# A decoder layer in one launch: the first projection by token halves, and block scales and low halves of the feed-forward moved between stages and engines

**Trace summary.** How to read it: one execution, slowest core, us unless ns; L and a number is a source line. 1 busy time by engine, 2 the same in 40 slices (tenths; PEclk the granted TensorE clock), 3 DMA queues, 4 the chain that set the end, 5 groups by cost and what they waited for, 6 DMA issues and landing times. The chain is left out here.

```text
span 1630.3 us, 33623 instructions
## 1 busy us (share of the span) xinstructions
PE 1441.0 (88%) x13927; PEld 902.8 (55%) x13927; DVE 1318.9 (81%) x1893; ACT 808.5 (50%) x1322; POOL 317.3 (19%) x281
## 2 busy tenths in 40 slices
PE   5787899999999999999999996868888887997577
PEld 3555556656666666666566563334544566664233
DVE  5697987987987987987987886288889876776995
ACT  3565564554555555655655642067766745221221
POOL 2011220220220220220230221035334332121000
PEclk9999999999999999999999998979999999999798
DMA  5111311311211210220210200120111113000000
GB/s 179 46 33 39 108 38 37 104 40 45 94 50 35 93 58 27 90 65 17 93 56 17 79 23 19 33 60 20 48 34 45 34 55 120 0 0 0 6 20 26
DMA packets 82350, 80.96 MB, mean 50 GB/s; under 512 B 15728, under 2 KB 63600, under 8 KB 82224
## 3 DMA queue, kind: packets, MB, share of 16 engines
q1 hardware_dynamic: 72768, 54.29, 11.0%
q0 software_dynamic: 9312, 24.66, 4.9%
q10 hardware_dynamic: 144, 0.16, 0.0%
HBM read 66.45 MB, written 12.65 MB: 49 GB/s over the span
## 5 line engine op out<-in xcount | busy, mean ns | idle before, releaser
L724 PE MATMUL OB<-o,aT 128*128 128x512 f16 x1536 | 339.9, 382 | 11.7 <-DVE o L507 11.7
L724 PEld LDWEIGHTS OB<-o,aT 128*128 128x128 f16 x1536 | 150.3, 98 | 197.1 <-issue 12.8
L724 PE MATMUL PJ<-w,XT 128*128 128x128 f16 x3072 | 185.9, 221 | 6.2 <-ACT lk_swap L378 6.2
L724 PEld LDWEIGHTS PJ<-w,XT 128*128 128x128 f16 x3072 | 180.6, 99 | 15.5 <-ACT lk_swap L378 8.7
L724 PE MATMUL PJ<-XT,w 128*128 128x512 f16 x768 | 172.9, 382 | 1.3 <-ACT lv L378 0.7
L378 ACT ACTIVATE lv<-PJ 128x512 f16<-128x512 f32 x64 | 38.2, 597 | 198.4 <-PE PJ L724 198.4
L367 POOL DMA_DIRECT2D scratch<-unit x22 | 12.7, 583 | 572.1 <-DVE unit L617 572.1
L724 PEld LDWEIGHTS PJ<-XT,w 128*128 128x128 f16 x768 | 73.7, 98 | 86.9 <-issue 4.0
L2035 PE MATMUL f_YB<-wd_ffn,f_hT 128*128 128x512 f16 (+1 forms) x264 | 69.2, 428 | 23.3 <-DVE f_hT L1948 23.3
L1120 POOL TENSOR_TENSOR x_qs<-x_qs,x_qsum 128x1024 f32<-128x1024 f32 x32 | 60.9, 1902 | 146.6 <-DVE x_qsum L1195 146.6
L659 DVE TENSOR_REDUCE k_raw<-s_sb 128x16 f32<-128x1024 f32 x32 | 39.0, 1220 | 51.4 <-ACT s_sb L469 51.4
(11 more groups left out here) (263 smaller groups left out, 3049.1 us busy)
## 6 DMA issues: line engine op xcount, KB each, us to landing
w_raw<-w_q SPq DMA_DIRECT2D x32, 256.0 KB, 2.7
w_raw<-w_lv SPq DMA_DIRECT2D x32, 256.0 KB, 3.7
o_raw<-w_o SPq DMA_DIRECT2D x8, 1024.0 KB, 5.8
o_raw<-w_lo SPq DMA_DIRECT2D x8, 1024.0 KB, 9.0
scratch<-unit POOLq DMA_DIRECT2D x20, 256.0 KB, 2.7
p_down<-scratch_d SPq DMA_DIRECT2D x4, 688.0 KB, 7.1
X<-x SPq DMA_DIRECT2D x8, 256.0 KB, 4.9
kv_raw<-w_k SPq DMA_DIRECT2D x8, 256.0 KB, 4.3
```

The lines of the kernel that those rows point to most:

```text
L724: last = nc.tensor.matmul(out, lhs(a), rhs(b), start=(n == 0), stop=(n == 3 * len(pairs) - 1))
```

**Starting point.**

| What | Value |
|---|---|
| Time, median of 3 runs | 1631.99 us (1627.57 to 1633.78) |
| Time of the profiled execution | 1632.21 us |
| Its span | 1630.3 us |
| Busy: TensorE, VectorE, ScalarE, GpSimd | 88%, 81%, 50%, 19% |
| First X tile read by VectorE | at 4.09 us |
| Statistics of all eight X tiles end | at 10.52 us |
| First transposes of X start | at 12.60 us |
| LQ product starts, key product starts | at 26.96 us, at 33.84 us |
| First half of the feed-forward, distance between tiles | 15.31 us |
| Last gate and up work ends on VectorE, second half starts | at 1500.3 us |
| Second half, distance between tiles on VectorE | 13.11 us |
| TensorE busy in 1500 to 1522 us, granted clock | 0.09 us, 0.54 |
| TensorE busy in 1522 to 1560 us, granted clock | 30.29 us, 0.82 |
| TensorE busy in 1592 to 1631 us, granted clock | 28.25 us, 0.89 |
| Last X tile of the output written by VectorE | at 1627.42 us |

**Task.**

```python
# attention: xn = layernorm(x);  lq = xn @ w_lq;  lk = lq @ w_lk;  then rope, softmax, w_o, w_lo
def _fp8_block_qdq(v):                       # blocks of 16 along the last axis
    s = jnp.maximum(jnp.max(jnp.abs(vb), axis=-1, keepdims=True) / 448.0, 1e-08)
    return ((vb / s).astype(jnp.float8_e4m3fn).astype(jnp.float32) * s).reshape(*lead, C)
def _quant_act(x2d, reorder_index, select_num):          # select_num = 128
    g = jnp.maximum(jnp.max(jnp.abs(x2d)) / (448.0 * 6.0), 1e-08)
    xr = (x2d / g)[:, reorder_index]
    normal, outl = xr[:, :n], xr[:, n:]
    q1 = _fp8_block_qdq(outl)
    q2 = _fp8_block_qdq(outl - q1)
    return (jnp.concatenate([_fp8_block_qdq(normal), q1, q2], axis=1), g)
A, g = _quant_act(x2, ri_in, SELECT)         # x2: 1024 x 512
h = silu(A @ Wg.T * g) * (A @ Wu.T * g)      # h: 1024 x 1376
Am, gm = _quant_act(h, ri_mid, SELECT)       # gm needs the largest |h| of all tokens
y = Am @ Wd.T * gm
```

**Patch.** The statistics of X are made for tiles 0 to 3 and then for 4 to 7; the transposes use four PSUM banks and two buffers of normalised tiles in place of two and one; the LQ product of the first 512 tokens is issued ahead of the wait for the last low halves. In the feed-forward the scales and reciprocals of a tile's blocks are made one tile later in the first half, without the floor that depends on the overall maximum; the floor is applied in the second half. There, scaling writes to a buffer of its own, the exponent step is gone and ScalarE makes the rounding constant by Abs and Relu, and TensorE makes the low half as a product of hq with the identity minus the high half; ScalarE copies it. The down product has two PSUM banks and puts the passes with the low half last. In the diff, "..." stands for lines left out.

```diff
-        xn = s_sb[:, :, :].rearrange("p a b -> p (a b)").rearrange("p (a b) -> p a b", a=2)
+        xn = [s_sb[:, :, :].rearrange("p a b -> p (a b)").rearrange("p (a b) -> p a b", a=2),
+              q_raw[:, :].rearrange("p (a b) -> p a b", a=2)]
...
+        def xt_bank(u):
+            return wide(TB[u % 4]) if u % 4 < 2 else PJ[u % 2][:, :].rearrange("p (k n) -> p k n", k=2)
...
+            for half in range(2):
+                act.wait_ge(var_ready, half + 1)
+                nc.scalar.activation(rs[:, 4 * half:4 * half + 4], rs[:, 4 * half:4 * half + 4], ACT.Sqrt)\
+                    .then_inc(root_ready, 1)
+                for u in range(4 * half, 4 * half + 4):
+                    if u == 3:
+                        act.wait_ge(wlq_loaded, 16)
+                        hi_of(wlq[:, 0], wlq_raw[:, :]).then_inc(wlq_hi, 1)
+                    act.wait_ge(xt_psum, u + 1)
+                    hi_of(xt_part(0, u), xt_bank(u), 1.0).then_inc(xt_hi, 1)
...
-            ins = layernorm_stats(dve, own, nc, X, st, mv, rs, x_loaded)
-            ins.then_inc(var_ready, 1)
-            dve.wait_ge(root_ready, 1)
-            own.link(nc.vector.reciprocal(rs[:, :], rs[:, :]))
+            def half_stats(half):
+                tiles = range(4 * half, 4 * half + 4)
+                for t in tiles:
+                    dve.wait_ge(x_loaded[t], 16)
+                    own.mark(layernorm_tile(nc, X, st, t))
+                own.wait()
+                for t in tiles:
+                    own.mark(nc.vector.bn_aggr(mv[:, t, :], st[:, t, :]))
+                own.wait()
+                nc.vector.tensor_scalar(rs[:, 4 * half:4 * half + 4], mv[:, 4 * half:4 * half + 4, 1], EPS, None, ALU.add)\
+                    .then_inc(var_ready, 1)
+
+            def half_root(half):
+                dve.wait_ge(root_ready, half + 1)
+                own.link(nc.vector.reciprocal(rs[:, 4 * half:4 * half + 4], rs[:, 4 * half:4 * half + 4]))
+
+            def normed(j):
+                if j >= 2:
+                    dve.wait_ge(xt_psum, 2 * j - 2)
+                for t in (2 * j, 2 * j + 1):
+                    nc.vector.tensor_scalar(xn[j % 2][:, t % 2, :], X[:, t, :], mv[:, t, 0:1], rs[:, t:t + 1],
+                                            ALU.subtract, ALU.mult).then_inc(xn_ready, 1)
+
             def xt_low(u):
                 dve.wait_ge(xt_hi, u + 1)
-                lo_of(xt_part(1, u), wide(TB[u % 2]), xt_part(0, u), 1.0).then_inc(xt_lo, 1)
-
-            for j in range(NT // 2):
-                if j >= 1:
-                    dve.wait_ge(xt_psum, 2 * j)
-                for t in (2 * j, 2 * j + 1):
-                    nc.vector.tensor_scalar(xn[:, t % 2, :], X[:, t, :], mv[:, t, 0:1], rs[:, t:t + 1],
-                                            ALU.subtract, ALU.mult).then_inc(xn_ready, 1)
-                if j >= 1:
-                    xt_low(2 * j - 2)
-                    xt_low(2 * j - 1)
-                if j == 2:
-                    dve.wait_ge(wlq_hi, 1)
-                    lo_of(wlq[:, 1], wlq_raw[:, :], wlq[:, 0], WS).then_inc(wlq_lo, 1)
-            xt_low(NT - 2)
-            xt_low(NT - 1)
+                lo_of(xt_part(1, u), xt_bank(u), xt_part(0, u), 1.0).then_inc(xt_lo, 1)
+
+            half_stats(0)
+            half_root(0)
+            normed(0)
+            normed(1)
+            half_stats(1)
+            xt_low(0)
+            xt_low(1)
+            half_root(1)
+            normed(2)
+            xt_low(2)
+            xt_low(3)
+            normed(3)
+            dve.wait_ge(wlq_hi, 1)
+            lo_of(wlq[:, 1], wlq_raw[:, :], wlq[:, 0], WS).then_inc(wlq_lo, 1)
+            for u in range(4, NT):
+                xt_low(u)
...
-            for j in range(NT // 2):
+            def x_transposes(j):
                 for b in range(2):
-                    if j >= 1:
-                        pe.wait_ge(xt_lo, 2 * j - 1 + b)
-                    cols = wide(TB[b]).rearrange("p k (s r q) -> p k s r q", s=2, q=SEQ)
+                    u = 2 * j + b
+                    if u >= 4:
+                        pe.wait_ge(xt_lo, u - 3)
+                    cols = xt_bank(u).rearrange("p k (s r q) -> p k s r q", s=2, q=SEQ)
                     for r in range(2):
                         pe.wait_ge(xn_ready, 2 * j + r + 1)
                         for c in (2 * b, 2 * b + 1):
                             ins = nc.tensor.transpose(cols[:, c - 2 * b, :, r, :],
-                                                      xn[:, r, c * P:(c + 1) * P], ident)
+                                                      xn[j % 2][:, r, c * P:(c + 1) * P], ident)
                     ins.then_inc(xt_psum, 1)
-            pe.wait_ge(xt_lo, NT)
-            pe.wait_ge(wlq_lo, 1)
-            for c in range(2):
+
+            def lq_half(c):
                 project(OB[c][:, :], [(lambda a, i=i: wlq[:, a, i, :], xt(i, c * HALF, HALF)) for i in range(KT)])\
                     .then_inc(lq_psum, 1)
+
+            for j in range(4):
+                x_transposes(j)
+            pe.wait_ge(wlq_lo, 1)
+            lq_half(0)
+            pe.wait_ge(xt_lo, NT)
+            lq_half(1)
...
+STEP = 2.0 ** 20 - 2.0 ** 10
+LEAST = 1e-37
...
-        h_split = sb("f_h_split", [P, NT, SPLIT])
+        hy = A16[:, :, :, :].rearrange("p a k n -> p (a k n)").bitcast(F32)[:, 0:2 * FF].rearrange("p (o n) -> p o n", o=2)
+        hso = sb("f_hso", [P, 2, SPLIT // QB16])
+        htop = sb("f_htop", [P, NT])
+        minus = sb("f_minus", [P, P], F16)
...
-        YB = ps("f_YB", [P, DM])
+        YB = GA
+        LB = [UA[i][:, :].rearrange("p (i n) -> p i n", i=4) for i in range(2)] + [ps("f_LB", [P, 4, P])]
...
-                nc.scalar.activation(mm[:, t % 2, :], mm[:, t % 2, :], ACT.Relu, scale=R4, bias=m_shift[:, :])\
+                nc.scalar.activation(mm[:, t % 2, :], hy[:, t % 2, :], ACT.Abs, scale=STEP).then_inc(s["m_ready"], 1)
+                act.wait_ge(s["m_ready"], 2 * t + 1)
+                nc.scalar.activation(mm[:, t % 2, :], mm[:, t % 2, :], ACT.Relu, bias=m_shift[:, :])\
                     .then_inc(s["m_ready"], 1)
...
+                for c in range(3):
+                    act.wait_ge(s["lo_full"], t * 3 + c + 1)
+                    for n, w, lo in transposed_parts(c):
+                        ins = copy(hT[0:n, 1, lo:lo + w, :], LB[c][0:n, lo - 4 * c:lo - 4 * c + w, :])
+                    ins.then_inc(s["ht_lo"], 1)
...
+            nc.vector.tensor_scalar(minus[:, :], ident, -1.0, None, ALU.mult).then_inc(s["constants"], 1)
...
+            def tile_scales(t):
+                dve.wait_ge(s["max_ready"], 2 * t + 2)
+                own.mark(nc.vector.tensor_reduce(htop[:, bass.ds(t, 1)], row(hmax[:, bass.ds(t, 1), :]), AX.X, ALU.max))
+                own.link(nc.vector.tensor_scalar(row(hs[:, 0, bass.ds(t, 1), :]), row(hmax[:, bass.ds(t, 1), :]),
+                                                 1 / FP8_MAX, LEAST, ALU.mult, ALU.max))
+                own.link(nc.vector.reciprocal(row(hs[:, 1, bass.ds(t, 1), :]), row(hs[:, 0, bass.ds(t, 1), :])))
+
             def body(t, last):
-                own.enter(PRO, t, BODY)
+                own.enter(PRO, 0, 0) if type(t) is int and t == 0 else own.enter(PRO - 3, t, BODY)
                 if not last:
                     token_ratios(t + 1)
                     token_rounding()
                 hidden(t, 0)
                 hidden(t, 1)
+                if type(t) is not int or t:
+                    tile_scales(t - 1)
...
-            with dve.Fori(0, NT - 1) as t:
+                assert last or own.n == BODY - 3 * (type(t) is int and t == 0), (own.n, BODY)
+
+            body(0, False)
+            with dve.Fori(1, NT - 1) as t:
                 body(t, False)
             body(NT - 1, True)
-            PRO1 = PRO + BODY * (NT - 1) + own.n
+            tile_scales(NT - 1)
+            PRO1 = PRO - 3 + BODY * (NT - 1) + own.n
             own.enter(PRO1, 0, 0)
-            dve.wait_ge(s["max_ready"], 2 * NT)
-            nc.vector.tensor_reduce(h1[:, :], hmax[:, :, :], AX.XY, ALU.max).then_inc(s["hmax_ready"], 1)
-            own.link(nc.vector.tensor_copy(h_split[:, :, :], H[:, :, FF - SPLIT:]))
+            own.wait()
+            nc.vector.tensor_reduce(h1[:, :], htop[:, :], AX.X, ALU.max).then_inc(s["hmax_ready"], 1)
             dve.wait_ge(s["hall_ready"], 1)
             own.link(nc.vector.tensor_scalar(gm[:, 0:1], hall[:, :], 1 / GSCALE, TINY, ALU.mult, ALU.max))
             own.link(nc.vector.tensor_scalar(hfloor[:, :], gm[:, 0:1], TINY, None, ALU.mult))
             own.link(nc.vector.reciprocal(gm[:, 1:2], gm[:, 0:1]))
-            own.link(nc.vector.tensor_scalar(gm[:, 2:3], gm[:, 0:1], 1 / WS, None, ALU.mult))
-            scales(hs[:, 0], hs[:, 1], hmax[:, :, :], hfloor[:, :])
-            nc.vector.tensor_scalar(hs[:, 2], hs[:, 0], gm[:, 1:2], None, ALU.mult).then_inc(s["scales_ready"], 1)
-            dve.wait_ge(s["scales_ready"], 1)
```

(103 more changed lines are left out.)

3 lines of the change are left out of this document (removed).

**Forecast.** The prediction took TensorE to pace attention and, slightly, the feed-forward's second half, and a GpSimd, VectorE and transpose cycle its first half. 6 us (start) + 18 (second half) - 5 (first half) = 19 us won: 1613 us, 80% within 1603 to 1623.

**After the run.** Change in run time: -1.1%.

The changed kernel takes 1615.25 us (median of 4 runs, 1614.74 to 1616.03) against 1631.88 us before: ratio 0.9891, 95% interval 0.9872 to 0.9909. It is 16.6 us faster; 1613 us was forecast. The profiled execution took 1616.03 us, its span is 1614.1 us.

What follows compares the result with a forecast made beforehand.

Steps and rivals of the forecast that it cites:

- The start: Kernel start up to the key product: LQ product at 20.7, key product at 27.5 instead of 33.84 us; about 6 us won.
- the second half's gain: Second half of the feed-forward: last product ends near 1609 instead of 1626.67 us, 18 us won.
- The first half: First half of the feed-forward: new scales cost about 1.3 us a tile, 0.8 us more in each of six tiles; 5 us lost.
- After the maximum: Second half of the feed-forward, between H and the first scaling: 5.4 us go, the reciprocal of 4.45 us among them.
- The second half's pace: Second half of the feed-forward: TensorE 10.9 us a tile, VectorE about 10.8 instead of 13.11; level, TensorE paces slightly.
- the 11 fp32 products: TensorE's tile in the second half of the feed-forward: 1.5 us for these products, priced at 17.5/128 us each.
- The first tile: First tile in the second half of the feed-forward: runs at the low clock, about 16 us.
- The rival of a slower time: Second half: added work finds TensorE at the low clock, 16 us a tile, kernel about 1645 us; chance of slower 0.04.
- The forecast of the sum: Whole kernel: 6 + 18 - 5 = 19 us won, so 1613 us.

**Why the prediction was right, and which terms it had wrong.**

The main cause of the 16.6 us is the second half of the feed-forward, which became 16.6 us shorter (127.1 to 110.5 us). The start won 5.4 us in the trace, and the block scales in the first half lost 5.9 us, which cancels it. About 5 us of the second half's gain are these same block scales, moved out of it; what remains without them is some 11.6 us.

**The start: 6 us forecast, 5.4 found, in part by luck.** The forecast put the LQ product at 20.7 and the key product at 27.5 us, from statistics of four tiles and four PSUM banks; they began at 21.05 and 27.28. But in the profiled execution VectorE waited 1.77 us for the fourth tile of X, against 0.60 us in the one before. In two traces with the new start in which it waited 0.59 and 0.68 us, the LQ product began at 19.6 and 19.8 us: the forecast of that step was 1 us too late, and the late load made up for it. That the gain passes whole through attention, which TensorE paces, held: 6.6 us at the key product, 5.4 at the feed-forward, and the time between the two is 1339.4 to 1343.7 us with either start. With the old start put back alone the kernel took 1623.52 us, 4.7 us more by ratio to the kernel before and 8.3 by the medians; in two pairs of traces with like loads of X the old start reaches the feed-forward 7.8 us (waits of 2.89 and 3.12 us) and 10.9 us later (0.60 and 0.59 us). Its size is known no better than this: the fourth tile kept VectorE waiting between 0.6 and 3.1 us from trace to trace.

**The first half: 5 us lost forecast, 5.9 lost.** The forecast read a cycle of 15.31 us through GpSimd's rounding, the last 128 columns and the transposes, with 0.48 us of wait for 1.3 us of new work. That mechanism is shown: TensorE's wait ahead of the transposes grew from 0.26 to 1.23 us and the tile to 16.30 us. With the scales moved ahead of the second of the four column parts of the hidden values, into VectorE's wait of 1.24 us for the second tanh, the tile was 15.31 us again and the kernel took 1607.92 us. The size was 0.8 us a tile in the forecast and is 0.98, because the new work lasts 1.46 us instead of 1.3: the scaling of 86 values takes 0.32 us there instead of 0.20 at the end of the phase, and 0.23 us pass between the reciprocal and the next instruction.

**After the maximum: 5.4 us forecast, 5.6 found.** From the last block maxima to the first scaling 2.8 us pass instead of 8.3. VectorE's large reciprocal (4.45 us) is the bulk. With the scales computed after the maximum the second half grew by 5.0 us and the first shrank by 5.9: where the change puts them, moving the scales wins nothing on balance. The forecast counted both sides, 5.4 won and 5 lost.

**The second half's pace: TensorE 10.9 against VectorE 10.8 us a tile forecast, 11.40 and 10.90 found.** That the two engines are level and TensorE paces slightly is shown from both sides: without the low pass of the down product (2.38 us of TensorE) the distance between tiles fell only to 10.90 us, and with the low halves back on VectorE it rose to 12.62. The term that was mis-sized is the 11 fp32 products, forecast at 1.5 us. They take 2.46 (1.79 and 0.67 us, from the start of each group to the start of what follows). The price was 17.5 us over 128 rows of a product in the cross-attention, but there each fp32 product is two rows: 16 sequences of 4 products make 64, 0.27 us a product. The profile of the changed kernel shows 22 rows for 11 products, 0.22 us a product. From start to start the transposes take 1.20, the subtraction and its gaps 0.6 and the down product 7.13 us; the sum is 11.40. The missed 0.96 us was partly hidden because these three were forecast at 1.4, 0.7 and 7.3 us, busy times whose ends reach into the next rows. Over seven tiles 3.5 us were missed. The first tile gave 2 of them back: its transposes lie 13.8 us ahead of the next ones, not about 16.

**What the forecast didn't name.** It counted the high passes before the low one as nothing. With one wait for all low halves put ahead of the down product, the second half took 11.1 us more, TensorE standing 1.2 us in each tile for ScalarE's copies. With that wait, the low halves on TensorE are the slower way: 121.6 us for the second half, against 113.1 us with VectorE making them and the high passes first. VectorE's low halves behind such a wait were not tried. In the order of the change, the low halves on TensorE are worth 2.6 us in the trace: with VectorE making them in the otherwise changed kernel, the second half lasted 113.1 us and the kernel took 1617.14 us, 1.9 us more, with ratio intervals that overlap.

Most of the second half's gain is elsewhere. Between the kernel before and that one with VectorE's low halves lie 14.0 us: 5.6 us from the last maxima to the first scaling, 3.7 us in seven shorter tiles (no exponent step, against new small scales), 4.6 us behind the last quantised tile, and 0.2 us up to the first. In the 4.6 us two things are mixed. The old kernel started the last two down products only after VectorE's low halves, and it ran the first of these two in 8.94 us, where 7.57 pass from its start to its end in the other. The 3.7 and the 4.6 us are read from the two traces; neither the missing exponent step nor the second PSUM bank of the down product was tried alone.

**The rival of a slower time**, TensorE at the low clock under the added work at 16 us a tile, didn't come about: from 1531 to 1611 us the granted clock was 1.00 (2.4 GHz) with TensorE busy without a gap until its last product, where before it was 0.89 and 0.85 with idle times of 1.5 to 4.6 us ahead of each down product. Work that filled TensorE's idle time went with the higher clock: the down product spans 7.3 us in each of these tiles, where in the kernel before it took 7.30 us twice and 8.68 to 10.03 us six times. With the low halves back on VectorE, TensorE waited 1.6 to 3.1 us for most tiles, the granted clock from 1531 to 1577 us was 0.91 again, and from the second tile on the 22 high passes took 4.92 to 6.42 us, against 4.91. How much of the gain is the clock's effect alone was not tried.

The forecast of the sum was 19 us; 16.2 came in the trace and 16.6 by the medians: 0.6 less from the start, 0.9 more lost in the first half, 1.4 less in the second half. All three misses point the same way.

The Trainium skill, in "TensorE: Matmul & The Clock Gate", section "Weight-path perf modes — Fast Weight Load (FWL) and DoubleRow", says that fast weight load is used with 128 weights in a type other than FP32. The trace agrees in direction: weight loads of the fp32 low product last 190 to 192 ns, those of the fp16 subtraction 98 ns for the same 128x128 block. The loads of the fp32 transposes lie between, at 141 ns.

**What to carry to other kernels.**

Before work is put "into a wait", find which wait: on the same engine, in the same tile, the scales cost 0.98 us behind the second column part, where VectorE waited only 0.48 us and the critical chain resumed, and nothing ahead of it, where it waited 1.24 us for another engine. When a step is handed from one engine to another, compute both engines' time per tile with the number of instructions that a product really makes, and let the product start with the operands that are there already: with TensorE as the pace, the order of passes was worth 11.1 us and the hand-over itself 2.6. When two traces of a start are compared, match the arrival of the first loads before crediting the difference to the code.

**What was not expected of the hardware.**

- An fp32 product of 128x128 by 128x128 with the identity shows as two matmul and two weight-load rows, 0.22 us together at full clock; a transpose of the same tile is one row, at 0.12 us a tile (1.36 us for 11).
- VectorE's scaling of 86 values (128x86, fp32) took 0.20 us in some tiles and 0.26 to 0.39 us in others of the changed kernel and of the one with the scales one place earlier. In all eleven long cases a GpSimd instruction was under way when it started, and it ended 0.05 to 0.1 us behind that instruction: for one, GpSimd ended at 1428.25 us and the scaling, begun at 1427.99, at 1428.31. In all five short cases GpSimd was idle at its start; one of these stands inside the loop, so the address that the loop computes is not the reason. The reductions and reciprocals beside it kept their 0.23 to 0.24 and 0.69 us. That GpSimd holds this one instruction back is read from the traces and was not tried by a run.
- Loads of X of the same program landed so differently that VectorE's wait for the fourth tile was 0.6, 0.7, 1.1, 1.2, 1.8 and 3.1 us in six traces. The feed-forward began anywhere in 8 us; part of that arises later, as the time from the key product to the feed-forward alone varied by 4.3 us.
